# First layer's experts take their rows in units of 128 instead of 256

### What does this kernel compute?

```python
# x: (3125, 256); 8 experts, hidden width 1024, each row goes to its best 2
probs = softmax(xt @ Wr + br)
top_p, top_idx = top_k(probs, 2)
weights = top_p / top_p.sum(-1)
xn = layernorm(xt)
xe = xn[None] * ln_g[:, None] + ln_b[:, None]
h  = gelu(einsum('end,edh->enh', xe, W1) + b1[:, None], approximate=False)
y  = einsum('enh,ehd->end', h, W2) + b2[:, None]
out = (weights * y[top_idx]).sum()
```

### Which lines change?

The units of the first layer's experts are cut to 128 rows: the table of marks, the multiple at which an expert's slots start, the tiles, the matmuls' width and the counts of the semaphores follow. The tile `py` and the tile `y` have one part instead of two, and each expert's range in the table counts units of 128. The matmuls into the hidden width (L1515) keep their 16 weight tiles for each unit and stream 128 columns past each instead of 256; the matmuls back (L1524) go from two sets of 8 for each unit to one, with 256 columns each as before. The last layer keeps 256.

```diff
--- before.py
+++ after.py
@@ -46,6 +46,8 @@
 BIG = 3e38
 UNIT = 256
 PU = UNIT // P
+WUNIT = 128
+PW = WUNIT // P
 PAIR = 2
 NPAIR = NC // PAIR
 HALF = NT // 2
@@ -1098,7 +1100,7 @@
     nc = g.nc
-    nu = -(-NP // UNIT)
+    nu = -(-NP // WUNIT)
     most = 1e5
     with ExitStack() as ctx:
         mask = g.sb(ctx, f"{name}_mask", [P, NT, ne])
@@ -1119,7 +1121,7 @@
             @block.scalar
             def _(act):
                 act.dma_start(tri, g.io["c_tri"]).then_inc(loaded, 16)
-                act.dma_start(marks, g.io["c_marks"]).then_inc(loaded, 16)
+                act.dma_start(marks, g.io["c_marks_wide"]).then_inc(loaded, 16)
             @block.gpsimd
             def _(pl):
@@ -1160,7 +1162,7 @@
                 link(nc.vector.tensor_tensor(a, inc, tot, ALU.subtract))
                 link(nc.vector.tensor_tensor(a, a, pp[:, 0, 0:NT * ne].rearrange("p (t e) -> p t e", e=ne), ALU.add))
-                link(nc.vector.scalar_tensor_tensor(out=a, in0=units[:, 1:2, :].to_broadcast(sh), scalar=float(UNIT),
+                link(nc.vector.scalar_tensor_tensor(out=a, in0=units[:, 1:2, :].to_broadcast(sh), scalar=float(WUNIT),
                                                     in1=a, op0=ALU.mult, op1=ALU.add))
                 link(nc.vector.scalar_tensor_tensor(out=inc, in0=a, scalar=-most, in1=mask,
@@ -1446,13 +1448,13 @@
     mt = hid // P
     w1s, w2s, b1s, wload = weights.w1, weights.w2, weights.b1, weights.loaded
     with ExitStack() as ctx:
-        xin = g.sb(ctx, f"{name}_xin", [P, PU, D])
-        xe = g.sb(ctx, f"{name}_xe", [P, KT, UNIT])
-        h = g.sb(ctx, f"{name}_h", [P, mt, UNIT])
-        y = g.sb(ctx, f"{name}_y", [P, PU, D])
+        xin = g.sb(ctx, f"{name}_xin", [P, PW, D])
+        xe = g.sb(ctx, f"{name}_xe", [P, KT, WUNIT])
+        h = g.sb(ctx, f"{name}_h", [P, mt, WUNIT])
+        y = g.sb(ctx, f"{name}_y", [P, PW, D])
         ph = g.ps(ctx, f"{name}_ph", [P, 4, MMN])
-        pt = g.ps(ctx, f"{name}_pt", [P, KT * UNIT])
-        py = g.ps(ctx, f"{name}_py", [P, PU, MMN])
+        pt = g.ps(ctx, f"{name}_pt", [P, KT * WUNIT])
+        py = g.ps(ctx, f"{name}_py", [P, PW, MMN])
         ended, loaded, turned, x_ready, summed, gelu_done, y_done, y_read, stored = (
             g.sem(f"{name}_{s}") for s in ("ended", "loaded", "turned", "x_ready", "summed", "gelu_done",
                                            "y_done", "y_read", "stored"))
@@ -1460,8 +1462,8 @@
         following_in = g.sem(f"{name}_following_weights")
         def bounds(eng, e):
-            return (eng.value_load(ranges[0:1, 0, ds(e, 1)], min_val=0, max_val=rows_out.shape[0] // UNIT - 1),
-                    eng.value_load(ranges[0:1, 1, ds(e, 1)], min_val=1, max_val=rows_out.shape[0] // UNIT))
+            return (eng.value_load(ranges[0:1, 0, ds(e, 1)], min_val=0, max_val=rows_out.shape[0] // WUNIT - 1),
+                    eng.value_load(ranges[0:1, 1, ds(e, 1)], min_val=1, max_val=rows_out.shape[0] // WUNIT))
         def units(eng, e, body):
             first, end = bounds(eng, e)
@@ -1478,14 +1480,14 @@
             @block.sync
             def _(sp):
                 def rows(dram, u):
-                    return dram[ds(u * UNIT, UNIT), :].rearrange("(k p) d -> p k d", p=P)
+                    return dram[ds(u * WUNIT, WUNIT), :].rearrange("(k p) d -> p k d", p=P)
                 sp.sem_inc(turned, 1)
                 sp.dma_start(xin, rows(rows_in, 0)).then_inc(loaded, 16)
-                total = sp.value_load(ranges[0:1, 1, ne - 1:ne], min_val=ne, max_val=rows_out.shape[0] // UNIT)
+                total = sp.value_load(ranges[0:1, 1, ne - 1:ne], min_val=ne, max_val=rows_out.shape[0] // WUNIT)
                 with sp.Fori(0, total) as u:
                     sp.wait_ge(turned, u + 2)
                     sp.dma_start(xin, rows(rows_in, u + 1)).then_inc(loaded, 16)
-                    sp.wait_ge(y_read, (u + 1) * PU + PU)
+                    sp.wait_ge(y_read, (u + 1) * PW + PW)
                     sp.dma_start(rows(rows_out, u), y).then_inc(stored, 16)
                 sp.wait_ge(stored, total * 16 + 16)
                 sp.sem_inc(ended, 1)
@@ -1497,8 +1499,8 @@
                 def flip(u):
                     for k in range(KT):
-                        for s in range(PU):
-                            mm = nc.tensor.transpose(pt[:, k * UNIT + s * P:k * UNIT + (s + 1) * P],
+                        for s in range(PW):
+                            mm = nc.tensor.transpose(pt[:, k * WUNIT + s * P:k * WUNIT + (s + 1) * P],
                                                      xin[:, s, k * P:(k + 1) * P], c.ident)
                     mm.then_inc(turned, 1)
                 pe.wait_ge(loaded, 16)
@@ -1512,14 +1514,14 @@
                             for m in range(mt):
                                 pe.wait_ge(gelu_done, u * mt + m + 1)
                                 for k in range(KT):
-                                    mm = nc.tensor.matmul(ph[:, m % 4, 0:UNIT], w1s[:, b, k, m * P:(m + 1) * P],
+                                    mm = nc.tensor.matmul(ph[:, m % 4, 0:WUNIT], w1s[:, b, k, m * P:(m + 1) * P],
                                                           xe[:, k, :], start=(k == 0), stop=(k == KT - 1))
                                 mm.then_inc(summed, 1)
                             pe.wait_ge(loaded, (u + 2) * 16)
                             flip(u)
                             pe.wait_ge(gelu_done, (u + 1) * mt + 4)
-                            for s in range(PU):
-                                pe.wait_ge(y_read, u * PU + s + 1)
+                            for s in range(PW):
+                                pe.wait_ge(y_read, u * PW + s + 1)
                                 for m in range(mt):
                                     mm = nc.tensor.matmul(py[:, s, 0:D], h[:, m, s * P:(s + 1) * P],
                                                           w2s[:, b, m, :], start=(m == 0), stop=(m == mt - 1))
@@ -1537,7 +1539,7 @@
                             v.wait_ge(turned, u + 2)
                             v.wait_ge(summed, u * mt + 1)
                             for k in range(KT):
-                                ins = nc.vector.tensor_scalar(xe[:, k, :], pt[:, k * UNIT:(k + 1) * UNIT],
+                                ins = nc.vector.tensor_scalar(xe[:, k, :], pt[:, k * WUNIT:(k + 1) * WUNIT],
                                                               ln[0][:, k, ds(e, 1)], ln[1][:, k, ds(e, 1)],
                                                               ALU.mult, ALU.add)
                             ins.then_inc(x_ready, 1)
@@ -1546,18 +1548,18 @@
             @block.scalar
             def _(act):
                 act.sem_inc(gelu_done, 4)
-                act.sem_inc(y_read, PU)
+                act.sem_inc(y_read, PW)
                 act.sem_inc(stored, 16)
                 def expert(e, i, b):
                     def unit(u):
                         for m in range(mt):
                             act.wait_ge(summed, u * mt + m + 2)
-                            act.wait_ge(y_done, u * PU + 1)
-                            nc.scalar.activation(h[:, m, :], ph[:, m % 4, 0:UNIT], ACT.Gelu,
+                            act.wait_ge(y_done, u * PW + 1)
+                            nc.scalar.activation(h[:, m, :], ph[:, m % 4, 0:WUNIT], ACT.Gelu,
                                                  bias=b1s[:, b, m:m + 1]).then_inc(gelu_done, 1)
-                        for s in range(PU):
-                            act.wait_ge(y_done, u * PU + s + 2)
+                        for s in range(PW):
+                            act.wait_ge(y_done, u * PW + s + 2)
                             act.wait_ge(stored, (u + 1) * 16)
                             nc.scalar.copy(y[:, s, :], py[:, s, 0:D]).then_inc(y_read, 1)
                     act.wait_ge(wload[b], (i + 1) * 48)
@@ -3843,6 +3845,8 @@
         "c_fold": (np.arange(P)[:, None] // HI + 3 * CW == np.arange(7 * CW)[None, :]).astype(f),
         "c_marks": np.broadcast_to(np.maximum(np.arange(-(-NP // UNIT), dtype=f) * UNIT, -1)
                                    - (np.arange(-(-NP // UNIT)) == 0), (P, -(-NP // UNIT))).astype(f),
+        "c_marks_wide": np.broadcast_to(np.maximum(np.arange(-(-NP // WUNIT), dtype=f) * WUNIT, -1)
+                                        - (np.arange(-(-NP // WUNIT)) == 0), (P, -(-NP // WUNIT))).astype(f),
         "c_headmask": (np.arange(D).reshape(KT, P).T[:, :, None] // (D // HD) == np.arange(HD)).astype(f),
     }
```

### Where does the old version spend its time?

How to read it: one execution, slowest core, us unless ns; L and a number is a source line. 1 busy time by engine, 2 the same in 40 slices (tenths; PEclk the granted TensorE clock), 3 DMA queues, 4 the chain that set the end, 5 groups by cost and what they waited for, 6 DMA issues and landing times. The chain is left out here.

```text
span 3589.6 us, 45958 instructions
## 1 busy us (share of the span) xinstructions
PE 2813.3 (78%) x12965; PEld 2088.7 (58%) x12966; DVE 2122.5 (59%) x5112; ACT 804.6 (22%) x1742; POOL 1192.4 (33%) x1255
## 2 busy tenths in 40 slices
PE   2999997989989446999956997767676666765797
PEld 1666666757757425888853555555455555543584
DVE  6999993655654630000036765887777777765345
ACT  0333331332323322332212331000000000003232
POOL 1322220110000043000031006777777777730505
PEclk9999998989999658999978997778777787877899
DMA  3555556657600024212225324444444444423224
GB/s 101 221 209 220 218 216 191 214 170 244 204 4 0 1 86 124 82 58 64 76 65 111 120 113 138 138 130 139 130 138 130 138 130 135 132 61 102 88 88 112
DMA packets 268307, 452.65 MB, mean 126 GB/s; under 512 B 48860, under 2 KB 195258, under 8 KB 264670
## 3 DMA queue, kind: packets, MB, share of 16 engines
q1 hardware_dynamic: 192104, 269.62, 22.2%
q0 software_dynamic: 55840, 159.65, 16.1%
q10 hardware_dynamic: 20246, 21.96, 2.0%
HBM read 287.20 MB, written 163.92 MB: 126 GB/s over the span
## 5 line engine op out<-in xcount | busy, mean ns | idle before, releaser
L530 PE MATMUL counts_acc<-onehot_lo,onehot_key 128*128 128x400 bf16 x2000 | 366.8, 338 | 39.5 <-DVE onehot_key L512 39.5
L2772 POOL DMA_INDIRECT relations_or_ring<-relation_rows,table_row x280 | 278.8, 996 | 343.6 <-POOLq L2383 258.6
L509 DVE TENSOR_SCALAR onehot_lo<-node_ids,source_lo 128x800 bf16<-128x800 int16 x1000 | 368.7, 442 | 0.0
L530 PEld LDWEIGHTS counts_acc<-onehot_lo,onehot_key 128*128 128x128 bf16 x2000 | 268.1, 139 | 138.7 <-DVE onehot_key L512 76.1
L1540 DVE TENSOR_SCALAR ffn_xe<-ffn_pt,xn_or_ring 128x256 f32<-128x256 f32 x60 | 29.9, 540 | 456.1 <-PE ffn_pt L1501 456.1
L2772 POOL DMA_INDIRECT tables_or_ring<-relation_rows,table_row x252 | 253.8, 1007 | 76.8 <-issue 75.2
L2772 POOL DMA_INDIRECT xn_or_ring<-relation_rows,table_row x252 | 252.4, 1002 | 76.8 <-issue 75.5
L2916 PE MATMUL att_po<-att_near,att_onehotT 128*128 128x64 f32 x1568 | 229.0, 306 | 28.6 <-issue 21.9
L2916 PEld LDWEIGHTS att_po<-att_near,att_onehotT 128*128 128x128 f32 x1568 | 215.8, 220 | 40.0 <-issue 39.2
L1515 PE MATMUL ffn_ph<-ffn_xe,wide_w 128*128 128x256 f32 x960 | 218.6, 386 | 8.6 <-ACT ffn_h L1557 7.2
L1524 PE MATMUL ffn_py<-wide_w,ffn_h 128*128 128x256 f32 x960 | 216.3, 384 | 5.1 <-ACT ffn_h L1557 5.1
(11 more groups left out here) (556 smaller groups left out, 5445.7 us busy)
## 6 DMA issues: line engine op xcount, KB each, us to landing
slab<-edge_counts SPq DMA_DIRECT2D x72, 768.0 KB, 4.4
edge_counts<-counts_rounded SPq DMA_DIRECT2D x100, 400.0 KB, 2.4
edge_counts_whole<-counts_out SPq DMA_DIRECT2D x100, 400.0 KB, 3.0
relation_rows<-tables_or_ring SPq DMA_DIRECT2D x25, 1056.0 KB, 3.9
att_targets<-targets SPq DMA_DIRECT2D x28, 896.0 KB, 5.2
slab<-edge_counts SPq DMA_DIRECT2D x24, 896.0 KB, 4.7
wide_w<-L_ffn_W ACTq DMA_DIRECT2D x14, 1024.0 KB, 7.5
expert_rows_in<-blank_rows POOLq DMA_DIRECT2D x34, 256.0 KB, 3.9
```

The lines of the kernel that those rows point to most:

```text
L509: nc.vector.tensor_scalar(oh_lo[:, k, j, 0:LO], c.nodes[:, 0:LO], lo[:, ds(at + j, 1)], None, ALU.is_equal)
L530: mm = nc.tensor.matmul(acc[:, k, h, 0:HALF_LO + h], oh_key[:, k, :, j], oh_lo[:, k, j, h * HALF_LO:(h + 1) * HALF_LO + h], start=False, s ...
L2772: self.nc.gpsimd.indirect_dma_start(self.slots[p % RING][:, j, :], None, self.rows_of, bass.IndirectOffsetOnAxis(ap=self.c.row[:, n:n + 1] ...
```

### How long did it take before?

| what | value |
| --- | --- |
| the profiled execution: time, span | 3591.39 us, 3589.6 us |
| granted TensorE clock, mean | 0.872 |
| PE, DVE, ACT, POOL busy in the span | 78%, 59%, 22%, 33% |
| units in `experts_wide` (stores of `expert_rows_out`) | 30 |
| first load of rows in `experts_wide` | 1360.88 us |
| PE busy, granted clock from 1400 to 1500 us | 97.66 us, 0.98 |
| PE busy, granted clock from 1700 to 1800 us | 96.23 us, 1.00 |
| PE busy, granted clock from 1352 to 1400 us | 24.83 us, 0.75 |

### Did it help?

About level: a run takes 0.36% more time than it did.

The changed kernel takes 3609.6 us (median of 10 runs, 3606.36 to 3613.32) beside 3595.59 us of the kernel before in the same runs: a ratio of 1.0036, with a 95% interval of 1.0027 to 1.0046. It is 14.0 us slower. The profiled execution has a span of 3606.8 us, 17.2 us over that of before.

The account below looks back on a forecast made before the run. The stage was taken as bound by TensorE. A 24 us gain against costs of +20, +20 and +3 us summed to +19 us, shaded a little to 3610 us, range 3580 to 3640 us.

Parts of the forecast that it names:

- the plain gain: Experts' stage: 54 units of 128 rows at 7.95 us replace 30 at 15.1 us, 429 us for 453, gaining 24 us.
- The 0.35 us put down to waiting for the last Gelu: In each small unit, TensorE waits about 0.35 us for the last Gelu, which fewer transposes cover.
- The smaller matmul: L1515 streaming 128 columns past each weight tile: 115 ns a record, 3.7 us a unit.
- The wait for rows in every unit: Row load, hidden behind 7.3 us before, comes 0 to 1.2 us late behind 3.7; 0.4 us a unit taken, +20 us.
- New experts: At seven new experts, TensorE waits 1.8 us longer for ScalarE and 1 us more for rows: 2.8 us each, +20 us.
- The start: At the stage's start, late loads hold two small units instead of two large ones: +3 us.

### Why was the prediction right in its sum, and where its terms missed?

The kernel became 14.0 us slower (3609.6 us, interval of the ratio 1.0027 to 1.0046), and 3610 us was forecast. The direction and the picture were right: less padding, given back in waits because half a unit hides half as much. That the number fits within 1 us is luck. The terms added up to +19 us, which was shaded to 3610 us, and they come that close to the measured 14.0 us because terms that missed cancel: +20 us was put on a wait that cost nothing, +11 us of table loads was left out, and the plain gain was put 9 us too high. One by one:

- **The plain gain was over-estimated.** Forecast: 54 units of 7.95 us for 30 of 15.1, a gain of 24 us. Measured: 55 of 7.75 for 30 of 14.72, a gain of 15.3 us. The new unit was 0.2 us better than thought, and the old one 0.4 us, since mean busy times of groups, with overlaps and the records at the lower clock in them, were added up where the distance between two stores gives a unit at once. These two errors cancel (54 units of 7.75 us would be a gain of 23.1 us); the 55th unit makes the difference. The 0.35 us put down to waiting for the last Gelu was right: a new unit needs 4.19 us from its first matmul to its matmuls back, 0.33 us more than half of the old one's 7.71.
- **The smaller matmul was sized well.** Forecast 115 ns a record. Measured: 32 records in 3.73 us with 0.28 us for the last, which is (3.73 - 0.28) / 31 = 111 ns.
- **The wait for rows in every unit failed.** Forecast: 0.4 us a unit, +20 us, from a first load that took 3.2 us to be used. Measured: a load of 128 KB is in use after 2.05 us, and in plain units the weight load of the transposes waits 0.29 us at most; the unit stays at 7.75 us with this wait and without. The step went wrong by taking the 3.2 us of the stage's first load, of 256 KB and beside the first requests for weights, for every unit; at that place a load of 128 KB took 2.70 us. The Trainium skill, DMA: Bandwidth & Descriptors, section Anatomy of one DMA, puts the fixed cost of a transfer on GpSimd's path at about 2.0 us, to which it adds the bytes at 436 GB/s: an estimate of 2.3 us for 128 KB by that page. The 2.05 us from issue to use seen here, on SyncE's queue, are somewhat below it.
- **The function table was not in the forecast.** ScalarE reloads it in each unit of the experts 0, 2 and 4, 1.28 us a time. Plain large units cover it (14.72 us with and without); plain small ones take 8.49 us for 7.75, +11.1 us in 15 units. With the table loaded once ahead of the loop the small units took 3595.46 us, 14.1 us less; the same edit gave large units 4.5 us. The Trainium skill, ScalarE: Activation LUTs, section What ACT_TABLE_LOAD costs, gives 1283 ns for such a load, which is this trace's mean. It adds about 1380 ns of drain for a switch to a different set; the loads here stand between two Gelus with nothing but a copy between them, and no such time is seen, as a load starts 0.06 us after the copy's end and the Gelu follows at once. The Trainium skill, ScalarE activation tables: per-element evaluation and per-set limits, section Table sets in the compiler and the runtime, says that the loads are placed per block, and the trace fits that: the load is run in each unit of the experts 0, 2 and 4.
- **New experts were nearly right in size.** Forecast +20 us for seven of them, 2.8 us each; measured +15.5 us, at six (the last has no request for weights behind it and costs 0.5 us). The two causes that were named are there: with no table load and at the full clock, the first new expert waits 2.27 us for the Gelu (0.73 before) and 1.50 us for the rows (0.58 before), 2.4 us more in the unit. Two things were missed. The wait of 2.4 us before, from which the step started, was put on ScalarE's DMA issues alone; it stood at one of two experts that also held a table load, as the row below shows, and at the others the wait for the Gelu was 0.5 to 0.7 us. And at three of the six the granted clock of the matmuls behind the wait fell, at one of them to 0.63 and 0.73 over 11 us. With GpSimd issuing the requests in place of ScalarE (and the table loaded once), the small-unit kernel took 3597.26 us for 3595.46: no gain, as the wait moved to the rows.

```profile
1517.49 1.28 ACT L1557 ACT_TABLE_LOAD   x1 [3.64 <-PE ffn_ph L1515]
```

- **The start** was forecast at +3 us and measured at +1.8.

The main cause, stated outright: a unit of 128 rows no longer covers what happens once a unit or once an expert. The five units less are worth 39.1 us (3648.74 us with the padding left in). The finer cut costs 53.0 us: 23 us in the plain time (60 x 7.75 against 30 x 14.72), 12.6 us in table loads, 12.6 us in units at new experts, and 4 us that were not placed. The table loads are the largest part of the 14.0 us: with the table loaded once in both kernels, small units are 4.2 us slower by the medians (3595.46 against 3591.26), which is not clear of noise.

### What carries over to other kernels?

When a unit of work is halved, list all that happens once a unit and once a group on the other engines (table loads, DMA requests, the order of load and store) and compare each with the work that the buffers in front of it now hold; here it was 1.95 us of TensorE in four PSUM banks against 3.6. Read the time of a unit as the distance between two stores, not as a sum of busy times. And when a wait has two causes that overlap, do not judge either by removing one: freeing ScalarE alone gained nothing, and what both are worth together was not measured here.

### What did the runs show of the hardware that was not expected?

A wait of TensorE can cost more than its length. With GpSimd issuing the requests for weights, a wait of 2.9 us for rows at a new expert was followed by 16 records in 5.31 us that take 3.72 at the full clock; on large units, a wait of 2.98 us by 32 records in 9.63 us for 7.17. The granted clock fell from 1.00 to between 0.63 and 0.85 over the stretches shown, and was back at 1.00 a unit later. It does not fall each time: on large units with GpSimd's requests a wait of 2.98 us was followed by the lower clock (the unit took 5.7 us more than a plain one), and waits of 2.85 and 3.15 us at other experts were not (2.6 and 2.9 us more). What decided between them was not found.

A load of rows issued within 1.2 us of the requests for 2 MB of weights was in use much later than one alone, whichever engine made the requests: for 128 KB, where TensorE waited for them, after 5.2 to 6.1 us and once 7.5, as against 2.05; for 256 KB after 7.0 to 8.5 us. On large units, taking the requests from ScalarE to GpSimd made the kernel 14.9 us slower, though TensorE waited less for ScalarE.
